# Moving the V bias's product with the output weights from the prologue into step 5 of group 0, and group 0's residuals into step 7

## The chip, the cores and the metric

The kernel runs on one core of a Trainium2 chip. The metric is the device time of one execution in microseconds (us). The core's engines work side by side and synchronise by semaphores: TensorE (PE in the profile, its weight loads PEld), VectorE (DVE), ScalarE (ACT), GpSimd (POOL) and SyncE (SP, which here only issues DMAs).

## The reference

`x` has 64 graphs of 128 nodes with 512 features; `adj` is a 0/1 mask of 128 x 128 for each graph. The kernel computes one masked attention layer with 16 heads of 32, a residual and a layernorm, all in float32:

```
q, k, v = heads(x @ Wq + bq), heads(x @ Wk + bk), heads(x @ Wv + bv)
scores  = q @ k.T / sqrt(32), set to -inf where adj == 0
out     = softmax(scores) @ v
y       = x + out @ Wo + bo
return (y - mean(y)) / sqrt(var(y) + 1e-5)
```

## The kernel before, in words

To keep float32 accuracy at 16-bit matmul speed, each operand is split into a high and a low float16 part, and each product is made of three (the scores: four) matmuls. ACT writes the high part of a result out of PSUM, DVE the low part.

**Work.** The 64 graphs go in 32 groups of two. A group has 8 steps, numbered s = 0 to 7; step s handles the attention of one block of 4 heads of one graph (unit (g, s)). In each step PE also runs one "bank", a product that fills one PSUM bank. The order is `TASKS`: Q0, Q1, K0, K1, V0, Y0, V1, Y1. The Q, K and V banks are those of the next group; Y0 and Y1 are the output products of the two graphs of the group before. Group 0 has no group before it, so in its steps 5 and 7 PE runs no bank.

**PE, step s of group g:** the bank; then `attend` for the unit three steps back (probabilities times V); then `scores` for the unit of the next step. `scores(g, s+1)` waits until DVE's `masked_max` of the unit before is done. A bank from step 2 on waits until DVE has written the low part of the bank two steps before (the two PSUM banks `proj_ps` take turns).

**DVE, step s:** `masked_max(g, s)` (four fused instructions, score plus mask and its maximum), `low_part_probs` of the unit before (128x512, tile `p_pair`), the low part of the bank of step s-1, `head_norm` of the unit four steps back (a reciprocal and a product), and in some steps more: the next group's mask in step 5, the residual sum and the moments (`y_and_moments`).

**ACT, step s:** the high part of the bank of step s-1, `exponentials(g, s)` (four instructions), `high_part_probs(g, s)`, and in steps 2 and 5 the high part of the x of two groups on.

**POOL** has no tie to the steps except its waits. Its queue holds, in program order, the residuals (`x_res = x_in + b_out`, one for each graph, 128x512), the low part of x two groups on (`low_part_x`) and the last normalisation.

**SP** issues loads, DMA transposes of `p_pair` and of the attention output, and stores. The load of x for group g+1 is issued in step 1 of group g and waits for both residuals of group g-1 (`res_made`).

**b_out.** As softmax rows sum to one, the V bias adds bv @ Wo to every row of the output. PE makes this row once, on all 128 partitions, from four float32 matmuls of 128x512 (`b_v_wide` times the raw Wo, which stays in `w_land`). DVE adds bo to it (L564), and POOL adds the sum `b_out` to x in each residual. In the kernel before, PE makes the product at the end of its prologue (L742 to L747), into the second `av_ps` bank, ahead of `scores(0, 0, 0)`; DVE adds bo in step 1 of group 0; POOL waits for that ahead of its first residual (L350); and the second `attend` waits for it too, as it writes the same bank (L714).

Of the kernel before, what the change touches and what calls it, by code (L numbers as in the profile page):

```python
# [18 lines left out]
GB = 2  # L19
# [3 lines left out]
def build_program(nc, x_rows, x_cols, adj, w_dram, b_cols, bo, out):  # L23
# [8 lines left out]
    KC = D // P  # L32
# [15 lines left out]
    Q, K, V, Y = "q", "k", "v", "y"  # L48
# [10 lines left out]
    def split_no(g, kind, i):  # L59

        return g * N_SPLIT + RANK[kind, i]

    def bank_of(kind, i, prologue=False):
        if prologue:
            return RANK[kind, i] % NB
        return TASKS.index((kind, i)) % NB
# [26 lines left out]
    def at_least(g, n):  # L93
        return not isinstance(g, int) or g >= n
# [23 lines left out]
    with ExitStack() as ctx:  # L118
# [14 lines left out]
        b_v_wide = sb("b_v_wide", [P, KC, P], F32)  # L133
# [6 lines left out]
        w_raw = {"q": w_land[0], "k": w_land[1], "v": x_res[:].rearrange("p i b d -> p (i b) d"), "o": w_land[0]}  # L140
# [31 lines left out]
        score_ps = [ps(f"score_ps{j}", [P, HC, S], F32) for j in range(HC)]  # L172
        proj_ps = [ps(f"proj_ps{i}", [P, D], F32) for i in range(NB)]
        av_ps = [ps(f"av_ps{i}", [P, D], F32) for i in range(2)]
        b_out_ps = av_ps[1]
        av_view = [a[:, 0:HC * AS].rearrange("p (h c) -> p h c", h=HC) for a in av_ps]

        xT_loaded = sem("xT_loaded")
# [2 lines left out]
        w_loaded = {n: [sem(f"w{n}_loaded{c}") for c in range(KC if n == "q" else 1)] for n in "qkvo"}  # L181
# [10 lines left out]
        bias_made = sem("bias_made")  # L192
# [127 lines left out]
        @block.gpsimd  # L320
        def _(pool):
            def residual(g, b, par, k):
                pool.wait_ge(x_loaded[par], 16 * dma_round(g, k))
                if at_least(g, 2):

                    pool.wait_ge(y_summed, batch(g - 2, b) + 1)
                pool.tensor_tensor(x_res[:, par, b], x_in[par][:, b], b_out[:], ALU.add).then_inc(res_made, 1)  # L327

            def normalize(g, b):
                n = batch(g, b)  # L330
                pool.wait_ge(moments_done, n + 1)
                pool.sem_inc(gpsimd_goes, 1)
                pool.tensor_scalar(minus_mean[b][:], moments[b][:, 0:1], -1.0, 0.0, ALU.mult,  # L333
                                   ALU.add).then_inc(ln_small, 1)
                pool.tensor_scalar(var_eps[b][:], moments[b][:, 1:2], 1.0, EPS, ALU.mult,
                                   ALU.add).then_inc(ln_small, 1)
                pool.wait_ge(ln_small, n * 3 + 2)
                pool.tensor_tensor(inv_std[b][:], var_eps[b][:], minus_half[:], ALU.pow).then_inc(ln_small, 1)
                pool.wait_ge(ln_small, n * 3 + 3)
                pool.sem_inc(gpsimd_goes, 1)  # L340
                pool.tensor_scalar(y[b][:], y[b][:], minus_mean[b][:], inv_std[b][:], ALU.add,
                                   ALU.mult).then_inc(ln_done, 1)

            def group(g, par, k):
                for s in range(SLOTS):
                    if s == 1 and at_least(g, 2):
                        normalize(g - 2, 1)
                    if s == 2:
                        if not at_least(g, 1):
                            pool.wait_ge(b_out_made, 1)  # L350
                        residual(g, 0, par, k)
                    if s == 4:
                        residual(g, 1, par, k)
                    if s in (3, 6) and has_x_next2(g):
                        low_part_x(pool, g + 2, (s - 3) // 3, par)
                    if s == 7 and at_least(g, 1):
                        normalize(g - 1, 0)

            pool.memset(minus_half[:], -0.5).then_inc(const_made, 1)
            pool.memset(masked_out[:], MASKED).then_inc(const_made, 1)  # L360
            pool.wait_ge(const_made, 2)
            all_groups(pool, group)
            normalize(LAST - 1, 1)
            normalize(LAST, 0)
            normalize(LAST, 1)
# [94 lines left out]
        def _(dve):  # L460
# [82 lines left out]
            def group(g, par, k):  # L543
                nxt = 1 - par
                for s in range(SLOTS):
                    masked_max(g, s, par)
                    before, slot = back(g, s, 1)
                    if exists(before):
                        low_part_probs(before, slot)
                    if s > 0 and TASKS[s - 1][0] != Y and has_next(g):  # L550
                        low_part_bank(g + 1, *TASKS[s - 1], nxt)
                    if s in (2, 4) and at_least(g, 1):
                        low_part_attn(g - 1, s // 4)
                    before, slot = back(g, s, LAG + 1)
                    if exists(before):
                        head_norm(before, slot)
                    if s == 0 and at_least(g, 2):
                        y_and_moments(g - 2, 1, par)
                    if s == 6 and at_least(g, 1):
                        y_and_moments(g - 1, 0, nxt)  # L560
                    if s == 1 and not at_least(g, 1):
                        dve.wait_ge(b_out_mm, 1)
                        dve.wait_ge(bo_loaded, 16)
                        dve.tensor_tensor(b_out[:], b_out_ps[:], b_out[:], ALU.add).then_inc(b_out_made, 1)  # L564
                    if s == 5 and has_next(g):
                        make_mask(g + 1, nxt, k + par)
# [41 lines left out]
        def _(pe):  # L608
            def mm(dst, lhsT, rhs, first, last):
                return pe.matmul(dst, lhsT, rhs, start=first, stop=last)  # L610
# [36 lines left out]
            def y_bank(g, b):  # L647
# [7 lines left out]
                    ins = mm(dst[:], aT[b][:, KC + ki], w_hi["o"][:, ki], False, ki == KC - 1)  # L655
                ins.then_inc(y_mm, 1)

            def step_bank(g, s, par):

                kind, i = TASKS[s]  # L660
                nxt = 1 - par
                if kind == Y:
                    if not at_least(g, 1):
                        return
                    if i == 1:
                        pe.wait_ge(y_summed, batch(g - 1, 0) + 1)
                    elif has_next(g):
                        pe.wait_ge(split_out, split_no(g + 1, K, 1) + 1)
                    else:
                        pe.wait_ge(y_summed, batch(g - 2, 1) + 1)  # L670
                    y_bank(g - 1, i)
                    return
                if not has_next(g):
                    return
                if s == 0:
                    pe.wait_ge(x_lo_done, x_half_no(g + 2, 0))
                if s >= 2:
                    pe.wait_ge(split_out, split_no(g + 1, *TASKS[s - 2]) + 1)
                elif not at_least(g, 1):

                    pe.wait_ge(split_out, split_no(g, V, s) + 1)
                elif s == 0:
                    pe.wait_ge(split_out, split_no(g, V, 1) + 1)
                elif at_least(g, 2):
                    pe.wait_ge(y_summed, batch(g - 2, 1) + 1)
                else:
                    pe.wait_ge(split_out, split_no(g, K, 1) + 1)
                split_bank(g + 1, kind, i, nxt)

            def scores(g, s, par):  # L690
# [14 lines left out]
            def attend(g, s, par):  # L705
                u = unit(g, s)
                b, c = s // KC, s % KC
                pe.wait_ge(p_turned[s % NT], 16 * turn_round(g, s))

                wait(pe, norm_done, u - 1)  # L710
                if c == 0:
                    pe.wait_ge(split_out, split_no(g, V, b) + 1)
                if isinstance(g, int) and u == 1:
                    pe.wait_ge(b_out_made, 1)  # L714
                for j in range(HC):
                    h = HC * c + j
                    o = av_view[s % 2][:, j, 0:AC]
                    mm(o, pT[s % NT][:, j], v_parts[par][:, b, h, V_HI:VC], True, False)
                    mm(o, pT[s % NT][:, HC + j], v_parts[par][:, b, h, V_HI:VC], False, False)
                    ins = mm(o[:, 0:DH], pT[s % NT][:, j], v_parts[par][:, b, h, V_LO:V_LO + DH], False, True)  # L720
                ins.then_inc(av_done, 1)
# [17 lines left out]
            for kind, i in RANK:  # L739
                if kind != Q:  # L740
                    pe.wait_ge(split_out, split_no(0, kind, i) - 1)
                split_bank(0, kind, i, 0, fresh=i == 0, prologue=True)  # L742
            pe.wait_ge(w_loaded["o"][0], 16)
            pe.wait_ge(bias_made, 2)
            for ki in range(KC):
                ins = mm(b_out_ps[:], b_v_wide[:, ki], w_raw["o"][:, ki], ki == 0, ki == KC - 1)
            ins.then_inc(b_out_mm, 1)  # L747
            scores(0, 0, 0)
            all_groups(pe, group)
            attend(LAST, SLOTS - 3, LAST % 2)  # L750
# [39 lines left out]
```

## Time and profile before

| | |
|---|---|
| median of 3 runs | 910.06 us (909.27 to 911.1) |
| the profiled execution | 910.95 us |
| its span, first to last instruction | 909.2 us |
| TensorE busy | 870.0 us, 96% of the span |
| VectorE busy | 809.6 us, 89% |
| ScalarE busy | 689.1 us, 76% |
| GpSimd busy | 273.0 us, 30% |
| mean granted TensorE clock | 0.986 of full speed |

Times in the trace count from the start of the span. Busy time is a sum over records, and records of matmuls overlap, so a busy PE is not PE at its peak. An engine's idle time costs something only where the next thing that the kernel's end depends on is waiting for it.

### The profile page before, as it was taken

How to read it: one execution, taken by the hardware profiler on the slowest of the kernel's cores; microseconds unless marked ns; L12 is line 12 of the kernel's file. 1: busy time of each engine (PE TensorE's matmuls, PEld its weight loads, DVE VectorE, ACT ScalarE, POOL GpSimd, SP SyncE). 2: the span in 40 equal slices, each digit the busy share in tenths (PEclk: the TensorE clock that was granted, in tenths of full speed). 3: DMA queues.
4: the chain of work that ended last, by engine and by line, in shares of the span. 5: the costliest groups of instructions: out<-in, count | busy, mean ns of one | idle time of the engine just before them, and what ended most of it. 6: DMA issues, size and time to landing. Idle time of an engine off the chain costs nothing.

```text
span 909.2 us, 34909 instructions
## 1 busy us (share of the span) xinstructions
PE 870.0 (96%) x11784; PEld 606.9 (67%) x11784; DVE 809.6 (89%) x3449; ACT 689.1 (76%) x1745; POOL 273.0 (30%) x386
## 2 busy tenths in 40 slices
PE   6989999999999999999999999999999999999954
PEld 4666667777666777666777666777766677766632
DVE  5789899989899999999999999998989999999984
ACT  5787788777787887777877778877778788777761
POOL 0122233332323333323333223333232333322222
PEclk9999999999999999999999999999999999999967
DMA  8277887876678877678877677787667887667863
GB/s 301 60 148 135 140 175 172 179 160 151 129 166 179 176 161 148 149 143 176 179 167 169 125 151 168 172 178 167 142 137 159 179 177 161 149 148 149 149 140 93
DMA packets 362287, 143.33 MB, mean 158 GB/s; under 512 B 340752, under 2 KB 344848, under 8 KB 361872
## 3 DMA queue, kind: packets, MB, share of 16 engines
q1 hardware_dynamic: 362256, 142.93, 73.3%
q8 instruction: 18, 0.29, 0.1%
q14 instruction: 13, 0.11, 0.0%
HBM read 42.21 MB, written 16.78 MB: 65 GB/s over the span
## 4 chain that ended last, share of the span: by engine, by line
PE 71%; DVE 21%; issue 4%; DMA 2%; DVEq 1%; ACT 0%; SPq 0%; POOL 0%; POOLq 0%; ACTq 0%
PE proj_ps L610 57%; PE score_ps L610 7%; PE av_ps L610 6%; DVE masked L497 6%; DVE p_pair L484 5%; DVE stats L526 3%; DVE y L523 3%; DVE qT_lo L477 1%; DVE v_parts L470 1%; DMA pT<-p_pair 1%; DVE minus_max L497 1%; DVE inv_sum L506 1%; DMA w_land<-weights 1%; DVE attn L511 0%; DMA aT<-a_pair 0%
## 5 line engine op out<-in xcount | busy, mean ns | idle before, releaser
L412 ACT ACTIVATE probs<-masked,minus_max 128x128 f32<-128x128 f32 x1024 | 326.9, 391 | 170.3 <-DVE minus_max L497 165.9
L497 DVE CUSTOM_DVE_ANT_0 masked<-score_ps,mask 128x128 f32<-128x128 f32 x1024 | 236.9, 287 | 48.2 <-PE score_ps L610 29.8
L484 DVE SCALAR_TENSOR_TENSOR p_pair<-probs,p_pair 128x512 f16<-128x512 f32 x256 | 196.6, 768 | 1.3 <-ACT p_pair L422 1.1
L422 ACT ACTIVATE p_pair<-probs 128x512 f16<-128x512 f32 x256 | 161.3, 630 | 13.3
L610 PE MATMUL proj_ps<-wo_hi,aT 128*128 128x512 f16 x512 | 166.4, 387 | 2.4 <-DMA aT<-a_pair 1.5
L230 POOL TENSOR_TENSOR xT_lo<-xT_raw,xT_hi 128x512 f16<-128x512 f32 x60 | 70.0, 1166 | 309.3 <-ACT xT_hi L375 309.3
L610 PE MATMUL proj_ps<-xT_hi,wq_hi 128*128 128x256 f16 x512 | 141.3, 276 | 11.3 <-DVE wq_lo L578 7.9
L610 PE MATMUL proj_ps<-xT_hi,wk_hi 128*128 128x256 f16 x512 | 140.3, 274 | 2.6 <-DVE qT_lo L477 2.4
L610 PE MATMUL proj_ps<-xT_lo,wq_hi 128*128 128x256 f16 x512 | 140.7, 275 | 0.0
L610 PE MATMUL proj_ps<-xT_hi,wq_lo 128*128 128x256 f16 x512 | 140.7, 275 | 0.0
L610 PE MATMUL proj_ps<-xT_hi,wk_lo 128*128 128x256 f16 x512 | 139.7, 273 | 0.0
L610 PE MATMUL proj_ps<-xT_lo,wk_hi 128*128 128x256 f16 x512 | 139.6, 273 | 0.0
L610 PEld LDWEIGHTS av_ps<-v_parts,pT 128*128 128x128 f16 x3072 | 113.6, 96 | 38.0 <-DMA pT<-p_pair 4.8
L610 PE MATMUL av_ps<-v_parts,pT 128*128 128x33 f16 (+1 forms) x3072 | 117.0, 178 | 4.3 <-DMA pT<-p_pair 4.1
L327 POOL TENSOR_TENSOR x_res<-x_in,b_out 128x512 f32<-128x512 f32 x64 | 95.1, 1487 | 35.4 <-DVE b_out L564 35.4
L610 PE MATMUL proj_ps<-wo_lo,aT 128*128 128x512 f16 x256 | 98.8, 386 | 0.0
L610 PE MATMUL proj_ps<-wv_hi,xT_hi 128*128 128x512 f16 x256 | 97.8, 382 | 0.8 <-DVE v_parts L470 0.8
L610 PE MATMUL proj_ps<-wv_lo,xT_hi 128*128 128x512 f16 x256 | 97.2, 380 | 0.0
L610 PE MATMUL proj_ps<-wv_hi,xT_lo 128*128 128x512 f16 x256 | 97.1, 379 | 0.0
L610 PEld LDWEIGHTS proj_ps<-wo_hi,aT 128*128 128x128 f16 x512 | 50.7, 99 | 64.0 <-issue 3.8
L333 POOL TENSOR_SCALAR minus_mean<-moments 128x1 f32<-128x1 f32 x64 | 12.2, 190 | 264.1 <-DVE moments L531 264.1
L497 DVE DVE_READ_ACCUMULATOR2_ANT minus_max<- 128x1 f32 x1024 | 85.0, 83 | 0.0
(58 smaller groups left out, 1523.0 us busy)
## 6 DMA issues: line engine op xcount, KB each, us to landing
xT_raw<-x_cols SPq DMA_DIRECT2D x32, 512.0 KB, 4.3
x_in<-x_rows SPq DMA_DIRECT2D x32, 512.0 KB, 5.0
out<-y SPq DMA_DIRECT2D x64, 256.0 KB, 2.6
adj_in<-adj SPq DMA_DIRECT2D x32, 128.0 KB, 2.4
pT<-p_pair SPq DMA_TRANSPOSE x256, 3.1
w_land<-weights SPq DMA_DIRECT2D x2, 1024.0 KB, 7.7
w_land<-weights SPq DMA_DIRECT2D x4, 256.0 KB, 5.5
x_res<-weights SPq DMA_DIRECT2D x1, 1024.0 KB, 9.6
```

What stands on the lines that cost most here:

```text
L230: eng.tensor_tensor(xT_lo[par][:, half], xT_raw[:, half], xT_hi[par][:, half], ALU.subtract).then_inc(x_lo_done, 1)
L327: pool.tensor_tensor(x_res[:, par, b], x_in[par][:, b], b_out[:], ALU.add).then_inc(res_made, 1)
L333: pool.tensor_scalar(minus_mean[b][:], moments[b][:, 0:1], -1.0, 0.0, ALU.mult, ALU.add).then_inc(ln_small, 1)
L412: ins = act.activation(probs[s % 2][:, j * S:(j + 1) * S], masked[s % 2][:, j], ACT.Exp, bias=minus_max[s % 2][:, j:j + 1], scale=-1.0)
L422: act.activation(p_pair[s % NT][:, 0:HW], probs[s % 2][:], ACT.Copy, scale=P_UP).then_inc(p_hi_done, 1)
L470: dve.tensor_tensor(v_parts[par][:, i, :, V_LO:V_LO + DH], src[:].rearrange("p (h d) -> p h d", h=HEADS), v_parts[par][:, i, :, V_HI:V_HI ...
L477: ins = dve.scalar_tensor_tensor(out=part[kind, "lo"][par][:, m, :], in0=src[:, c * TOK:(c + 1) * TOK], scalar=b_qk_up[:, row, m:m + 1], i ...
L484: dve.scalar_tensor_tensor(out=p_pair[s % NT][:, HW:2 * HW], in0=probs[s % 2][:], scalar=P_UP, in1=p_pair[s % NT][:, 0:HW], op0=ALU.mult, ...
L497: ins = dve.tensor_tensor_reduce(masked[s % 2][:, j], score_ps[j][:, s % HC], mask[par][:, s // KC], -EXP_SCALE, 3.0e38, ALU.add, ALU.min, ...
L523: dve.scalar_tensor_tensor(out=y[b][:], in0=proj_ps[y_bank_of(g, b)][:], scalar=1.0 / (UP * UP), in1=x_res[:, par, b], op0=ALU.mult, op1=A ...
L526: dve.bn_stats(stats[b][:], y[b][:]).then_inc(stats_done, 1)
L610: return pe.matmul(dst, lhsT, rhs, start=first, stop=last)
```

## The change

Five edits:

- PE makes the product no longer in the prologue but in step 5 of group 0, in place of the absent Y0 bank, ahead of that step's `attend` and `scores` (`b_out_bank`). It waits there for the low part of the K1 bank.
- The product's PSUM bank is `proj_ps[1]`, the bank of Y0 (and K1), and no longer the second `av_ps`. The wait in the second `attend` is gone.
- DVE adds bo in step 6 of group 0, no longer in step 1.
- PE's Q1 bank in step 1 of group 1 waits for `b_out_made` (it writes the same PSUM bank) instead of the low part of K1.
- POOL makes both residuals of group 0 at its step 7, behind both `low_part_x` of group 2, no longer in steps 2 and 4. Other groups keep theirs.

```
-        b_out_ps = av_ps[1]
+        b_out_ps = proj_ps[bank_of(Y, 0)]
...
-                    if s == 2:
-                        if not at_least(g, 1):
-                            pool.wait_ge(b_out_made, 1)
-                        residual(g, 0, par, k)
-                    if s == 4:
-                        residual(g, 1, par, k)
+                    if s in (2, 4) and at_least(g, 1):
+                        residual(g, s // 4, par, k)
...
+                    if s == 7 and not at_least(g, 1):
+                        pool.wait_ge(b_out_made, 1)
+                        for b in range(GB):
+                            residual(g, b, par, k)
...
-                    if s == 1 and not at_least(g, 1):
+                    if s == 6 and not at_least(g, 1):
                         dve.wait_ge(b_out_mm, 1)
                         dve.wait_ge(bo_loaded, 16)
...
+            def b_out_bank():
+                pe.wait_ge(split_out, split_no(1, K, 1) + 1)
+                pe.wait_ge(w_loaded["o"][0], 16)
+                pe.wait_ge(bias_made, 2)
+                for ki in range(KC):
+                    ins = mm(b_out_ps[:], b_v_wide[:, ki], w_raw["o"][:, ki], ki == 0, ki == KC - 1)
+                ins.then_inc(b_out_mm, 1)
...
                     if not at_least(g, 1):
+                        if i == 0:
+                            b_out_bank()
                         return
...
-                    pe.wait_ge(split_out, split_no(g, K, 1) + 1)
+                    pe.wait_ge(b_out_made, 1)
...
-                if isinstance(g, int) and u == 1:
-                    pe.wait_ge(b_out_made, 1)
...
-            pe.wait_ge(w_loaded["o"][0], 16)
-            pe.wait_ge(bias_made, 2)
-            for ki in range(KC):
-                ins = mm(b_out_ps[:], b_v_wide[:, ki], w_raw["o"][:, ki], ki == 0, ki == KC - 1)
-            ins.then_inc(b_out_mm, 1)
```

## Rows read from the trace of the kernel before

**Rows 1.** The page: the chain that ended last, by engine.
```profile
PE 71%; DVE 21%; issue 4%; DMA 2%; DVEq 1%; ACT 0%; SPq 0%; POOL 0%; POOLq 0%; ACTq 0%
```

**Rows 2.** The chain, 22 to 60 us: start, length, what.
```profile
46.05 0.29 DVE masked L497
...
54.15 2.78 PE proj_ps L610 x24
```

**Rows 3.** The timeline of PE, group 0: start, length, idle before in brackets.
```profile
25.97 3.60 PE L610 MATMUL av_ps<-w_land,b_v_wide 128*128 128x512 f32 x8
...
29.50 0.24 PE L610 MATMUL score_ps<-kT_hi,qT_hi 32*128 32x128 f16 x4
...
32.56 0.23 PE L610 MATMUL score_ps<-kT_hi,qT_hi 32*128 32x128 f16 x4
...
45.42 0.24 PE L610 MATMUL score_ps<-kT_hi,qT_hi 32*128 32x128 f16 x4
...
45.75 0.47 PE L610 MATMUL av_ps<-v_parts,pT 128*128 128x33 f16 x12
...
47.04 0.23 PE L610 MATMUL score_ps<-kT_hi,qT_hi 32*128 32x128 f16 x4 [0.82 <-DVE minus_max L497]
...
48.25 0.39 PE L610 MATMUL proj_ps<-wv_hi,xT_hi 128*128 128x512 f16 x1 [0.80 <-DVE v_parts L470]
...
50.85 0.46 PE L610 MATMUL av_ps<-v_parts,pT 128*128 128x33 f16 x12
...
51.23 0.24 PE L610 MATMUL score_ps<-kT_hi,qT_hi 32*128 32x128 f16 x4
```

**Rows 4.** The timeline of DVE and ACT, 27 to 36 us.
```profile
27.74 2.49 DVE L578 SCALAR_TENSOR_TENSOR wo_lo<-w_land,wo_hi 128x512 f16<-128x512 f32 x4
30.15 0.28 DVE L497 CUSTOM_DVE_ANT_0 masked<-score_ps,mask 128x128 f32<-128x128 f32 x1
...
30.99 0.08 DVE L497 DVE_READ_ACCUMULATOR2_ANT minus_max<- 128x1 f32 x1
...
32.95 0.82 ACT L402 ACTIVATE qT_hi<-proj_ps,b_qk_up 128x256 f16<-128x256 f32 x2
...
34.63 0.87 DVE L477 SCALAR_TENSOR_TENSOR qT_lo<-proj_ps,b_qk_up,qT_hi 128x256 f16<-128x256 f32 x2
35.41 0.68 DVE L564 TENSOR_TENSOR b_out<-av_ps,b_out 128x512 f32<-128x512 f32 x1
```

**Rows 5.** The timeline of POOL and of DVE beside it, 36 to 51 us.
```profile
36.24 1.27 POOL L327 TENSOR_TENSOR x_res<-x_in,b_out 128x512 f32<-128x512 f32 x1 [35.39 <-DVE b_out L564]
...
46.90 0.69 DVE L484 SCALAR_TENSOR_TENSOR p_pair<-probs,p_pair 128x512 f16<-128x512 f32 x1
...
49.56 1.16 POOL L230 TENSOR_TENSOR xT_lo<-xT_raw,xT_hi 128x512 f16<-128x512 f32 x1 [6.45 <-ACT xT_hi L375]
...
49.70 1.57 DVE L484 SCALAR_TENSOR_TENSOR p_pair<-probs,p_pair 128x512 f16<-128x512 f32 x1
...
50.67 1.72 POOL L327 TENSOR_TENSOR x_res<-x_in,b_out 128x512 f32<-128x512 f32 x1
```

**Rows 6.** Stretches: length, busy time by engine, then PEclk, DMA share, GB/s.
```profile
46.00:54.00 8.00, 4.87 (x93) 2.75 (x89) 7.69 (x35) 6.11 (x17) 2.83 (x2) 1.00 0.51 89
...
865.00:866.00 1.00, 0.54 (x24) 0.36 (x12) 0.97 (x4) 1.00 (x4) 0.00 (x0) 1.00 0.01 1
866.00:867.00 1.00, 0.00 (x0) 0.00 (x0) 0.96 (x2) 0.63 (x2) 0.00 (x0) 0.53 0.36 73
...
879.00:880.00 1.00, 1.00 (x5) 0.33 (x4) 0.92 (x3) 1.00 (x4) 0.00 (x0) 0.65 0.92 172
```

**Rows 7.** The timeline of PE, 868 to 877 us.
```profile
868.41 0.29 PE L610 MATMUL score_ps<-kT_hi,qT_hi 32*128 32x128 f16 x4 [2.87 <-DVE minus_max L497]
...
876.29 0.29 PE L610 MATMUL score_ps<-kT_hi,qT_hi 32*128 32x128 f16 x4 [0.80 <-DVE minus_max L497]
```

**Rows 8.** The timeline of SP's queue, 57 to 62 us.
```profile
60.78 0.58 SPq L238 DMA_DIRECT2D x_in<-x_rows  x1
```

## The prediction

> **What bounds the kernel now.** I read the page first. The chain of work that ended last lies on PE for 71% of the span and on DVE for 21% [rows 1], so a change counts where one of these two sets the pace, and I need the chain of the stretch that the change touches. The chain of 22 to 60 us shows it: PE holds it through the start of group 0, DVE takes it at 46.05 (step 5, with the first step that has no bank) and hands it back at 54.15, when PE starts the first bank of group 1 [rows 2]. PE then works without a pause to speak of, so I take the start of that bank, 54.15, as the mark: what it moves by, the end moves by.
>
> The timeline of PE gives the places. The product of b_v and Wo starts at 25.97, the next work (`scores(0,0)`) at 29.50, so it holds PE for 3.53 us. `scores` follow at 32.56 (unit 1), 45.42 (5), 47.04 (6) and 51.23 (7). In step 5 PE waits 0.82 us for DVE's maximum, in step 6 another 0.80 for V0's low part [rows 3]. The reader should see two things: 3.53 us go from a place where PE is the chain, and they come back in a place where PE's waits are 1.62 us long.
>
> **The change part by part.** I follow PE's clock through group 0.
>
> *Prologue.* Without the product `scores(0,0)` starts at 25.97 and Q0's bank, that much earlier too, ends at 29.0. But `scores(0,1)` waits for `masked_max(0,0)`, and DVE does not get to it sooner: it makes Wo's low part until 30.2 and starts the maximum at 30.15, straight behind, and ends it at 30.99 + 0.08 = 31.07 [rows 4]. (Q0's bank takes 2.73: a step of 32.56 - 29.50 = 3.06 less 0.33 for the scores.) With 0.06 to 0.15 for the semaphore I put `scores(0,1)` at 31.18, against 32.56: a gain of 1.38 of the 3.53. The other 2.15 become a wait of PE, some 2.0 us after the last matmul.
>
> *Steps 2 to 4.* K0's bank waits for Q0's low part, which used to be early enough. ACT's high part of Q0 stays at 32.95 to 33.77, since it stands behind the exponentials of unit 0, which depend on DVE's 31.07. DVE then needs 0.87 [rows 4]: done about 34.70 to 34.80, while PE would be ready at 31.18 + 3.06 + 0.33 = 34.57. That is 0.16 to 0.37 lost; I take 0.24. V0's bank waits for K0's low part, and here POOL comes in: `low_part_x` no longer stands behind a residual and meets DVE's `low_part_probs(0,2)`. By the same steps (an estimate) DVE wants to start it at 39.0, POOL, released by ACT, is busy from 38.8 to 39.9, K0's low part ends near 41.4 and PE is ready for V0 at 41.3: with the semaphore 0.16 lost, 0 if the two miss each other, 0.3 at most.
>
> The row for that meeting: a `low_part_probs` takes 0.69 alone; at 49.70 it started 0.14 after POOL's 1.16 us of `xT_lo` and took 1.57; POOL's next, the residual at 50.67, took 1.72 where one alone takes 1.27 [rows 5]. So these two operations don't overlap: each waits until the other is through.
>
> *Step 5.* The product runs at 3.53. From `scores(0,5)` to `scores(0,6)` there are then 45.75 - 45.42 = 0.33 for the scores, 3.53, and 51.23 - 50.85 = 0.38 for an `attend` [rows 3]: 4.24, where it was 1.62. So 2.62 are lost. In step 6 V1's bank then finds V0's low part ready and starts 0.33 after the scores, where it started 1.21 after: 0.88 come back. DVE, which had the chain here, is now ahead of PE: it adds bo (0.68 [rows 4]) between maximum 6 and maximum 7, while PE is in V1's bank; without that cover it would cost its 0.68.
>
> The sum up to `scores(0,7)`: -1.38 + 0.24 + 0.16 + 2.62 - 0.88 = +0.76.
>
> *Step 7.* Call the start of `masked_max(0,6)` T. DVE is through with it after 0.85 (30.15 to 30.99 [rows 4]), with `low_part_probs` after another 0.60 (0.69 less the overlap with the next instruction), with `head_norm` after 0.41 (an estimate for two small instructions); the sum with bo takes 0.68, so POOL starts the residuals at T + 2.54 + 0.15 = T + 2.69 (0.15 is the gap from DVE's 35.41 + 0.68 to POOL's 36.24 [rows 4, 5]). They are two of 1.27, and group 1's first residual right behind, which waits for nothing either: POOL is busy without a gap from T + 2.69 to about T + 6.5. `masked_max(0,7)` starts at T + 3.31 (V1's bank and `attend`, 51.23 - 48.25 = 2.98, and 0.33 [rows 3]) and ends for the next instruction at T + 4.16; then `low_part_probs(0,6)` has to start, and the second residual holds it from T + 3.94 to T + 5.13. Lost: 0.95. Bounds: 0 if POOL starts 0.25 later and DVE gets in first, 1.27 if it comes right behind the residual's start. V1's low part stands behind it on DVE, and the mark waits for that. So the mark moves by 0.76 + 0.95 = +1.71.
>
> The wait moved into POOL's queue hits nothing else: behind it stands group 1's first residual, needed in step 6 of that group, and SP's load of x for group 2, issued at 60.78 [rows 8], needs both residuals of group 0, which end near 55. Q1's new wait in group 1 is for a sum that is ready over 3 us before. The removed wait of the second `attend` released nothing late. All these cost nothing.
>
> *The clock of PE.* The change makes two new waits of PE: 2.0 us ahead of `scores(0,1)`, and about 1.9 us ahead of the mark (with only 0.33 of scores in the 0.9 + 1.9 us behind the last `attend`). The trace shows the granted clock fall from 2.4 to 1.2 GHz in such a wait, near the end: PE was busy for 0.54 of 865 to 866, stopped, and the clock fell in 866 to 867 [rows 6], in the first half of a wait of 2.87 us that ended at 868.41 [rows 7]. It did not fall in 46 to 54, where PE is busy for 4.87 of 8 us and its waits are of 0.8 [rows 3, 6]. When work came back at 876.29 [rows 7], the clock was down until some 0.65 into 879 to 880 [rows 6], 3.4 us. At half the clock 3.4 us of banks lose 1.7. The first wait hides the 0.24 and 0.16 above behind that loss, so a fall there costs 1.3 more, one ahead of the mark 1.7. Bounds: nothing, and both (3.0). The new waits are nearer to the 2.87 than to the 0.8; as the one row with a fall does not tell how often such a wait has one, I take one of the two, 1.3.
>
> [...]
>
> *The sum.* -1.38 + 0.40 + 1.74 + 0.95 + 1.3 = +3.0. Against its own execution: span 909.2 + 3.0 = 912.2, and 1.75 around it (910.95 - 909.2) make 913.95. That execution lies 0.89 above the median of the runs, 910.06; I move the median by the same 3.0, to **913.1**.
>
> **The rivals.**
>
> *No fall of the clock.* For it: no fall in 46 to 54 [rows 6]. Against it: the fall at 866, early in its wait [rows 6, 7]. Time: 910.06 + 1.71 = 911.8.
>
> *POOL misses DVE in step 7* (the mechanism on the not-slower side). It decides at 0.25 us: if the first residual starts that much later against `masked_max(0,7)`, `low_part_probs(0,6)` gets in ahead of the second residual and waits for nothing. For it: the distance is small, and the first operation of its kind on POOL may start late. Against it: a lag of 0.15 in the row. PE's last wait shrinks to 0.95 then, so a fall is less likely too. Time: 910.06 + 0.76 = 910.8; with a fall ahead of `scores(0,1)`, 912.1.
>
> *Both falls.* 910.06 + 1.71 + 3.0 = 914.8. For it: the second wait is as long as the first and emptier.
>
> *The product is hidden.* If DVE, not PE, still set steps 5 to 7, PE's 3.53 would lie in its waits, and the 1.38 of the prologue would remain: 910.06 - 1.38 + 0.40 = 909.1. It needs waits of 3.53; steps 5 and 6 have 1.62, and those of step 7 lie behind the product's effect. If executions of before also had the clock fall in 46 to 54, and the product kept it up, this could reach 909.1 - 1.7 = 907.4.
>
> **How the numbers follow.** The forecast, one fall and the meeting in step 7: 0.34. The meeting without a fall: 0.22. No meeting and no fall 0.12, no meeting and a fall 0.08. Both falls 0.14. Hidden 0.10. A measurement of this kernel tells about 0.2% from no change, 1.8 us: below 908.2 and above 911.9. Slower are the forecast, both falls, the fall without the meeting, and 0.09 of the meeting alone, whose 911.8 lies on the line with bounds on either side: 0.34 + 0.14 + 0.08 + 0.09 = 0.65. Same are the other 0.13 of it, no meeting 0.12 and half of hidden 0.05: 0.30. Faster: 0.05. The range goes from 910.4, under the case without meeting or fall, to 915.2, over that with both; it leaves out hidden and the longer spells at the low clock.
>
> **What the profile after would show.** Right: `scores(0,1)` near 31.2; the product at 44.8 for 3.5; `scores(0,7)` near 52.0; a `low_part_probs` of about 1.6 us beside residuals near 54; the mark near 55.9; PEclk of 0.5 for some us behind 31 or 55. Wrong: `scores(0,7)` before 51.2 (hidden), the mark under 55.0 (no meeting), a full clock throughout. What would make it wrong as a whole: a change of the rhythm of the later groups, in which POOL, DVE and the transposes meet in another phase than before; the mark would then not carry to the end.

## The result, and the profile after

| | before | after |
|---|---|---|
| median, first comparison (8 executions each) | 910.29 us (909.26 to 911.89) | 913.02 us (912.18 to 914.99) |
| ratio, with its 95% interval | | 1.0032 (1.002 to 1.0043) |
| the profiled execution, span | 909.2 us | 911.2 us |
| median, second comparison (35 and 12 executions) | 912.65 us | 913.04 us |
| ratio, second comparison | | 1.0014 (1.000 to 1.0027) |

The changed kernel takes longer, by 0.32% where 913.1 us was forecast. The second comparison, with more executions, gives less than half of that: the changed kernel's median is the same, and the kernel before takes 2.4 us longer. Both have to be explained. (A ratio here is worked out from all executions of both kernels; it is not exactly the quotient of the two medians.)

The page of the changed kernel, chain by engine, is that of [rows 1]:

```profile
PE 71%; DVE 21%; issue 4%; DVEq 1%; DMA 1%; ACT 1%; SPq 0%; POOL 0%; POOLq 0%
```

Its chain of 22 to 62 us (start, length, what), beside [rows 2]:

```profile
30.96 0.20 DVE masked L497
...
33.77 0.73 ACT qT_hi L402 x2
...
35.47 2.79 PE proj_ps L610 x24
...
45.49 3.63 PE proj_ps L610 x8
...
54.24 1.41 DVE p_pair L484
55.65 0.61 DVE v_parts L470
56.26 0.14 issue
56.39 2.78 PE proj_ps L610 x24
```

At the start of group 0 the chain is now DVE's and ACT's (PE waits for the first maximum, then for Q0's low part), in step 5 it is the product, and at the end a `low_part_probs` of twice its length. The mark, the first bank of group 1, has gone from 54.15 to 56.39.

Not all of these 2.24 us are the change's. The high part of V1, which ACT writes as soon as the last bank of the prologue is through, starts 0.73 later in this execution, before any line that was changed runs. One line of the timeline of ACT, kernel before:

```profile
26.17 0.60 ACT L393 ACTIVATE v_parts<-proj_ps 128x512 f16<-128x512 f32 x1 [1.99 <-PE proj_ps L610]
```

and after:

```profile
26.90 0.60 ACT L393 ACTIVATE v_parts<-proj_ps 128x512 f16<-128x512 f32 x1 [1.99 <-PE proj_ps L610]
```

Over all traces of this study, of any kernel, this moment lies between 25.42 and 26.90, so I count from it. From V1's high part to the mark it is 54.15 - 26.17 = 27.98 before and 56.39 - 26.90 = 29.49 after: **+1.51** by the change.

What follows the mark I split at the mask of the last group, which DVE makes in step 5 of the group before it. Kernel before, then after:

```profile
856.25 0.41 DVE L538 SCALAR_TENSOR_TENSOR mask<-adj_in,masked_out 128x256 f32<-128x256 int32 x1
```

```profile
857.99 0.42 DVE L538 SCALAR_TENSOR_TENSOR mask<-adj_in,masked_out 128x256 f32<-128x256 int32 x1
```

From the mark to this mask it is 802.10 before and 801.60 after, and from there to the end of the span 52.95 and 53.21. So the 2.0 us between the two spans are 0.73 of the start, 1.51 of group 0, -0.50 of the groups between and 0.26 of the end. In the -0.50 the kernel before loses about 0.5 in group 2, which the trace of e1, the same kernel, does not (801.57 from mark to mask).

The timeline of PE after, beside [rows 3]:

```profile
31.86 0.23 PE L610 MATMUL score_ps<-kT_hi,qT_hi 32*128 32x128 f16 x4 [1.94 <-DVE minus_max L497]
...
34.92 0.23 PE L610 MATMUL score_ps<-kT_hi,qT_hi 32*128 32x128 f16 x4
...
38.19 0.23 PE L610 MATMUL score_ps<-kT_hi,qT_hi 32*128 32x128 f16 x4
...
45.08 0.23 PE L610 MATMUL score_ps<-kT_hi,qT_hi 32*128 32x128 f16 x4
...
45.42 3.70 PE L610 MATMUL proj_ps<-w_land,b_v_wide 128*128 128x512 f32 x8
...
49.34 0.23 PE L610 MATMUL score_ps<-kT_hi,qT_hi 32*128 32x128 f16 x4
...
52.66 0.23 PE L610 MATMUL score_ps<-kT_hi,qT_hi 32*128 32x128 f16 x4
...
56.39 0.27 PE L610 MATMUL proj_ps<-xT_hi,wq_hi 128*128 128x256 f16 x1 [1.60 <-DVE v_parts L470]
```

The two new waits are there, 1.94 us ahead of `scores(0,1)` and 1.60 ahead of the mark. The timeline of POOL after, beside [rows 5]:

```profile
39.55 1.16 POOL L230 TENSOR_TENSOR xT_lo<-xT_raw,xT_hi 128x512 f16<-128x512 f32 x1 [38.70 <-ACT xT_hi L375]
...
52.61 4.16 POOL L327 TENSOR_TENSOR x_res<-x_in,b_out 128x512 f32<-128x512 f32 x3 [2.23 <-DVE b_out L564]
```

and that of DVE:

```profile
39.68 1.57 DVE L484 SCALAR_TENSOR_TENSOR p_pair<-probs,p_pair 128x512 f16<-128x512 f32 x1
...
50.83 0.69 DVE L484 SCALAR_TENSOR_TENSOR p_pair<-probs,p_pair 128x512 f16<-128x512 f32 x1
...
54.16 1.49 DVE L484 SCALAR_TENSOR_TENSOR p_pair<-probs,p_pair 128x512 f16<-128x512 f32 x1
```

Both meetings took place: units 2 and 6's `low_part_probs` (39.68 and 54.16) are long because POOL came first. In this execution the granted clock stays at full in both waits. That is one of the prediction's signs of being wrong, and the 911.2 can't tell what a fall costs.

### The profile page after: what moved, and what is told of

Read it like the earlier page. It is cut to its first block, busy times and chain, and to the rows that moved or that the text cites. A ratio compares the mean times of both kernels' runs of the same rounds, so it can differ in the third digit from the quotient of the medians.

```text
span 911.2 us, 34909 instructions
## 1 busy us (share of the span) xinstructions
PE 871.9 (96%) x11784; PEld 607.1 (67%) x11784; DVE 811.1 (89%) x3449; ACT 689.2 (76%) x1745; POOL 272.4 (30%) x386
## 4 chain that ended last, share of the span: by engine, by line
PE 71%; DVE 21%; issue 4%; DVEq 1%; DMA 1%; ACT 1%; SPq 0%; POOL 0%; POOLq 0%
PE proj_ps L610 58%; PE score_ps L610 7%; PE av_ps L610 6%; DVE masked L497 6%; DVE p_pair L484 5%; DVE y L523 3%; DVE stats L526 2%; DVE qT_lo L477 1%; DVE v_parts L470 1%; DVE minus_max L497 1%; DMA w_land<-weights 1%; DVE inv_sum L506 1%; DMA aT<-a_pair 0%; DVE attn L511 0%; DVEq L495 0%
```

## The experiments

Twelve kernels were run. For all of them two things are given: the median with its ratio to the kernel before on the same chip, and, from the trace, the time from V1's high part to the mark. Of each execution the mean granted clock is known, too, and a fall in group 0 lowers it. I count those under 0.9855 (0.986 and more on one side, 0.985 and less on the other). The falls of the last groups, which every trace has, are in the mean as well, and their length varies. The last 51 us of the changed kernel's first trace, and of e12, a trace of the kernel before (length, busy time by engine, then PEclk, DMA share, GB/s):

```profile
860.20:911.20 51.00, 29.78 (x366) 14.81 (x363) 33.61 (x134) 21.17 (x55) 13.08 (x26) 0.73 0.50 109
```

```profile
856.00:907.00 51.00, 28.52 (x380) 15.08 (x372) 34.86 (x142) 21.57 (x55) 13.07 (x26) 0.76 0.55 114
```

The first has a mean clock of 0.985 without any fall in group 0, from its end alone; e12 has 0.987. So 0.985 does not tell where a fall lies. The last column counts only 0.984 and less, which in this study no trace without a fall in group 0 has (e2 has 0.981 and e5 0.984, both with falls in group 0).

| kernel | median us | ratio to before | V1's high part to the mark | executions under 0.9855 | at 0.984 or less |
|---|---|---|---|---|---|
| e1 before again | 912.99 | 1.0009 (0.9994 to 1.0024) | 27.99 | 8 of 12 | 5 |
| e2 after again | 913.04 | 1.0014 (1.000 to 1.0027) | 30.73 | 6 of 12 | 5 |
| e3 residuals wait | 912.24 | 1.0001 (0.9988 to 1.0014) | 28.69 | 4 of 12 | 4 |
| e4 after, waits filled | 912.37 | 1.0000 (0.9987 to 1.0012) | 29.50 | 0 of 12 | 0 |
| e5 after, no product | 912.96 | 1.0016 (1.0004 to 1.0028) | 27.70 | 11 of 12 | 2 |
| e6 residuals alone | 912.42 | 1.0009 (0.9994 to 1.0024) | 28.75 | 6 of 12 | 5 |
| e7 product spread | 910.13 | 0.9983 (0.9971 to 0.9996) | 27.19 | 3 of 12 | 0 |
| e8 after, Wo low later | 911.13 | 0.9996 (0.9985 to 1.0008) | 27.37 | 7 of 12 | 5 |
| e9 before, waits filled | 910.23 | 0.9981 (0.997 to 0.9993) | 28.00 | 0 of 12 | 0 |
| e10 spread, Wo low later | 907.62 | 0.9949 (0.9935 to 0.9964) | 25.05 | 0 of 6 | 0 |
| e11 before, Wo low later | 911.07 | 0.9995 (0.998 to 1.001) | 28.22 | 5 of 12 | 3 |
| e12 before, one trace | 908.76 | | 28.00 | 0 of 1 | 0 |

The kernel before, beside them on three chips, is under 0.9855 in 21 of 35, 14 of 35 and 12 of 23 executions, and at 0.984 or less in 8, 8 and 9. The median spans of those under 0.9855 are 911.4, 911.45 and 911.5 us, those of the others 908.15, 908.6 and 909.1: a difference of 2.4 to 3.2. Not all of it need be group 0's: two executions of this kernel without a fall in group 0, its first trace and e12, differ by 2.2 (909.2 and 907.0), and 1.41 of that lies behind the mask of the last group, which e12 makes here:

```profile
855.46 0.41 DVE L538 SCALAR_TENSOR_TENSOR mask<-adj_in,masked_out 128x256 f32<-128x256 int32 x1
```

**e1 and e2, both kernels again.** No edit.

> The kernel before once more, for the spread of its own executions. Places theory (the loss is made in group 0, place by place, and the start of the span varies by chance): the ratio to itself is 1.000 within 0.1%, spans between 907.5 and 910 us, and the end of V1's bank in the prologue lies anywhere from 25.9 to 26.8. Clock theory (falls of the clock make a part of the loss): every execution of this kernel has a mean clock of 0.986 to 0.988, and none falls below.

> The changed kernel once more. Places theory: +1.5 us from scores(0,1) to the first bank of group 1, in this trace as in the first one, and a median 1.5 to 2 us over the kernel before; the 0.7 us of the first trace's prologue is chance and is not there again. Clock theory: the median is 2.7 us over, and some executions, of a mean clock under 0.984, are 1.5 us or more longer than the rest. Start theory (the change itself makes the prologue later): V1's bank ends near 26.9 again.

The start theory is out: V1's high part starts at 26.04 in the new trace of the changed kernel, earlier than in the first trace of the kernel before. On the kernel before both other theories were wrong: 8 of its 12 executions are under 0.9855, where the clock theory gave it none, and the spans reach 912.6 us, where the places theory had 910. On the changed kernel both missed the median, 0.4 over the kernel before where they had 1.5 to 2 and 2.7; the mark in the trace of e2 is later by more than the places theory's 1.5, and that trace happens to be one with a low clock. Its stretches (length, busy time by engine, then PEclk, DMA share, GB/s):

```profile
30.00:31.00 1.00, 0.00 (x1) 0.01 (x3) 0.94 (x9) 0.03 (x1) 0.00 (x0) 1.00 0.00 0
31.00:32.00 1.00, 1.00 (x22) 0.84 (x23) 0.39 (x3) 1.00 (x4) 0.00 (x0) 0.96 0.00 0
32.00:33.00 1.00, 1.00 (x7) 0.69 (x6) 0.59 (x7) 0.97 (x3) 0.00 (x0) 0.50 0.00 0
...
35.00:36.00 1.00, 1.00 (x22) 0.62 (x19) 0.00 (x0) 0.63 (x2) 0.00 (x0) 0.84 0.95 186
...
55.00:56.00 1.00, 0.17 (x12) 0.00 (x0) 1.00 (x2) 0.97 (x5) 1.00 (x2) 0.90 0.00 0
56.00:57.00 1.00, 0.23 (x2) 0.20 (x3) 0.97 (x4) 0.59 (x1) 1.00 (x1) 0.50 0.00 0
...
61.00:62.00 1.00, 1.00 (x10) 0.73 (x9) 0.00 (x0) 0.00 (x0) 0.00 (x0) 0.50 0.45 78
62.00:63.00 1.00, 1.00 (x31) 0.84 (x29) 0.00 (x0) 0.84 (x2) 0.00 (x0) 0.68 0.99 268
```

Both falls are there, each behind one of the two waits. The first one (31.9 to 35.3) takes the time to the mark from 29.49 to 30.73: 1.24 us. The second holds from 55.8 to 62.6, with PE at work from 56.77. What it costs is read from the mask of group 2, in the changed kernel's first trace and in this one:

```profile
75.89 0.42 DVE L538 SCALAR_TENSOR_TENSOR mask<-adj_in,masked_out 128x256 f32<-128x256 int32 x1
```

```profile
78.94 0.41 DVE L538 SCALAR_TENSOR_TENSOR mask<-adj_in,masked_out 128x256 f32<-128x256 int32 x1
```

It comes 75.89 - 56.39 = 19.50 behind the mark there and 78.94 - 56.77 = 22.17 here: 2.67 us. The span is only 1.6 longer than that of the first trace, since this execution starts 0.86 earlier and its end takes 1.4 less.

**e3, POOL's residuals behind `low_part_probs(0,6)`.**

```
                         pool.wait_ge(b_out_made, 1)
+                        pool.wait_ge(p_lo_done, unit(0, 6) + 1)
                         for b in range(GB):
```

> The changed kernel, with one more wait of POOL: the residuals of group 0 start only when low_part_probs(0,6) is done. Lock theory (a residual holds DVE's low_part_probs(0,6) in step 7): this instruction falls from 1.49 to 0.69 us, the first bank of group 1 starts 0.8 to 0.9 earlier, and the kernel is 0.8 us shorter than the changed one, about 1 us over the kernel before. Rival (the mark waits for something else, V1's high part or the maximum): the instruction is shorter but the bank starts where it did, and the time stays.

The timeline of DVE in step 7 of this kernel (its lines are numbered one higher):

```profile
53.14 0.69 DVE L485 SCALAR_TENSOR_TENSOR p_pair<-probs,p_pair 128x512 f16<-128x512 f32 x1
```

and that of PE at the mark:

```profile
54.57 0.27 PE L611 MATMUL proj_ps<-xT_hi,wq_hi 128*128 128x256 f16 x1 [0.80 <-DVE v_parts L471]
```

The instruction is back at 0.69, PE's wait has gone from 1.60 to 0.80, and the mark comes 29.49 - 28.69 = 0.80 earlier: the lock theory, to the hundredth. The medians (912.24 here, 913.04 in e2) differ by as much, but their spread is too wide to show it; against the kernel before, which was expected to be about 1 us shorter, it came out level (1.0001).

**e4, the changed kernel with its waits filled.**

```
+                    if s == 0 and not at_least(g, 1):
+                        fill(av_ps[0], 8)
...
+                            if not at_least(g, 1):
+                                pe.wait_ge(b_out_made, 1)
+                                fill(proj_ps[bank_of(Y, 0)], 7)
```

> The changed kernel, with matmuls whose results nobody reads in PE's two new waits: 8 of 128x512 (1.73 us) behind Q0's bank in step 0, 7 (1.51 us) behind scores(1,0) in step 7. Clock theory: no execution is 1.5 us or more over the rest any more, the mean clock is 0.986 or more in all, and the median falls by 0.5 to 1.5 us against the changed kernel. Places theory: the same median within 0.3 us, since the waits were there anyway; only the rare long executions go.

The mark is where it was (29.50), and no execution of 12 has a low mean clock any more, against 6 of 12 beside it: the falls come from these two waits. At 0.984 or less it is 0 of 12 against 5 of 12. The longest execution is 913.44, where the changed kernel had 915.2. The median falls by 0.7.

**e5, without the product.** The kernel leaves out the V bias's product with Wo and adds bo to what K1's bank left in PSUM, so it serves for its times alone.

```
-                for ki in range(KC):
-                    ins = mm(b_out_ps[:], b_v_wide[:, ki], w_raw["o"][:, ki], ki == 0, ki == KC - 1)
-                ins.then_inc(b_out_mm, 1)
...
-                        dve.wait_ge(b_out_mm, 1)
```

> The changed kernel without the product: PE's four float32 matmuls are left out, and DVE adds bo to what K1's bank left in PSUM, so b_out is not the reference's. Places theory: PE's 3.5 us in step 5 had only 1.6 us of waits to hide in, so scores(0,7) comes 1.5 to 1.8 us earlier than in the changed kernel and the time falls by 1 to 1.8 us, to within 0.5 us of the kernel before. Rival (the product is hidden in step 5, and the loss is POOL's and the clock's): the time falls by less than 0.5 us.

The trace does what the places theory says, 29.49 - 27.70 = 1.79 to the mark. The time does not: 912.96, and longer than the kernel before. Without the product PE stands idle in steps 5 to 7, and its stretches show what that does:

```profile
52.00:54.00 2.00, 0.46 (x17) 0.35 (x18) 1.97 (x6) 1.79 (x5) 2.00 (x2) 0.93 0.50 94
54.00:56.00 2.00, 2.00 (x10) 1.37 (x11) 2.00 (x10) 1.59 (x5) 1.55 (x2) 0.50 0.68 131
56.00:58.00 2.00, 2.00 (x16) 1.54 (x14) 0.48 (x3) 1.07 (x3) 0.00 (x0) 0.72 0.45 64
```

The clock falls just as the mark's bank begins, and 11 of 12 executions are under the line, the highest share of all kernels (9 of them at 0.985, which does not tell where the fall lies). In this trace the fall costs 1.54: the next scores start 4.55 behind the mark, where the changed kernel's start 3.01 behind. I had not seen this: the product in step 5 also keeps PE busy there. The clock is not the whole loss, though. Another 2.1 us are gone by 128 us, at full clock, with waits of PE such as this one:

```profile
99.11 0.47 PE L609 MATMUL av_ps<-v_parts,pT 128*128 128x33 f16 x12 [0.64 <-DMA pT<-p_pair]
```

Why the transposes come later there was not tested, and the one execution with a mean clock of 0.986 takes 912.91, as long as the others.

**e6, the residuals alone.** The kernel before, with the second half of the change.

```
+                    if s == 7 and not at_least(g, 1):
+                        pool.wait_ge(b_out_made, 1)
+                        for b in range(GB):
+                            residual(g, b, par, k)
```

> The kernel before with one part of the change alone: group 0's two residuals at POOL's step 7, the product still in the prologue. Lock theory: POOL has three residuals of 1.27 us behind its second low_part_x, from 50.7 to 54.6, one of them meets low_part_probs(0,6) at 52.7, which becomes longer by 0.3 to 1.2 us, and the kernel is 0.3 to 1.2 us longer than before. Rival (POOL's order costs nothing, all is PE's): within 0.2 us of the kernel before.

The timeline of POOL in this kernel:

```profile
50.01 4.62 POOL L327 TENSOR_TENSOR x_res<-x_in,b_out 128x512 f32<-128x512 f32 x3
```

that of DVE in step 7:

```profile
52.05 1.45 DVE L484 SCALAR_TENSOR_TENSOR p_pair<-probs,p_pair 128x512 f16<-128x512 f32 x1
```

and that of PE at the mark:

```profile
54.25 0.27 PE L610 MATMUL proj_ps<-xT_hi,wq_hi 128*128 128x256 f16 x1 [1.56 <-DVE v_parts L470]
```

The meeting comes with this half of the change alone: 28.75 against 27.98, +0.77. The timed ratio, 1.0009, is too wide to tell this from nothing.

**e7, the product in four parts.** One matmul each behind the `attend` of step 5, ahead of V1, behind the `attend` of step 7 and behind `scores(1,0)`.

```
+                    if s == 6 and not at_least(g, 1):
+                        b_out_part(1)
                     step_bank(g, s, par)
...
+                    if s in (5, 7) and not at_least(g, 1):
+                        b_out_part(s - 5)
...
                             scores(g + 1, 0, nxt)
+                            if not at_least(g, 1):
+                                b_out_part(3)
```

> The changed kernel with the product cut into its four matmuls of 0.88 us: one behind the attend of step 5, one ahead of V1's bank in step 6, one behind the attend of step 7, one behind scores(1,0); DVE adds bo in step 0 of group 1. Places theory: each lies in a wait of PE of 0.7 to 0.9 us, so step 5 costs nothing, the prologue's gain of 1.4 less 0.4 stays, and the time is 0 to 1 us under the kernel before, 2 to 3 us under the changed one. Rival (DVE's chain of steps 5 to 7 sets the pace, its sum with bo and POOL's residuals included): within 0.5 us of the changed kernel.

PE's timeline, each part between two pieces of work that used to be apart by as much:

```profile
45.63 1.10 PE L610 MATMUL proj_ps<-w_land,b_v_wide 128*128 128x512 f32 x2
47.00 1.13 PE L610 MATMUL proj_ps<-w_land,b_v_wide 128*128 128x512 f32 x2
51.65 1.10 PE L610 MATMUL proj_ps<-w_land,b_v_wide 128*128 128x512 f32 x2
53.02 1.13 PE L610 MATMUL proj_ps<-w_land,b_v_wide 128*128 128x512 f32 x2
53.98 0.27 PE L610 MATMUL proj_ps<-xT_hi,wq_hi 128*128 128x256 f16 x1
```

The mark comes 0.79 earlier than before (27.19), and there is no wait ahead of it. The kernel is 0.17% shorter than the kernel before, by the ratio.

**e8 and e11, Wo's low part later**, in the changed kernel and in the kernel before: DVE's four instructions move from the prologue to steps 0 to 3.

```
                 for c in range(KC):
+                    if n != "o":
+                        low_part_w(n, c)
...
+                    if s < KC and not at_least(g, 1):
+                        low_part_w("o", s)
```

> The changed kernel with the low part of Wo (four DVE instructions of 0.69 us) out of DVE's prologue, one in each of steps 0 to 3 of group 0. Places theory: DVE reaches masked_max(0,0) 2.4 us earlier, scores(0,1) no longer waits, the prologue's gain grows from 1.4 to 3.5 us, and the time falls by 1 to 2.1 us against the changed kernel, to about the kernel before. Rival (ACT, busy with Wo's high part until 28.8, or the banks' low parts bind instead): the time falls by less than 0.7 us.

> The kernel before, with only Wo's low part moved out of DVE's prologue into steps 0 to 3. Places theory: the product holds PE until 29.5 all the same, so scores(0,1) comes no earlier and the time is that of the kernel before within 0.3 us; DVE's gain is worth something only with the product gone. Rival (DVE alone sets the start of group 0): 1 to 2 us shorter.

In e8 `scores(0,1)` starts at 28.58, without a wait, 2.96 behind V1's high part, where it was 4.96 in the changed kernel. The mark gains 29.49 - 27.37 = 2.12 against it and 0.61 against the kernel before; the timed ratio, 0.9996, doesn't resolve the latter. Its seven executions with a low mean clock are only 0.3 longer in the median than the other five (spans of 909.4 and 909.1), which was not followed up. In e11 the same move is worth nothing: 28.22, +0.24 to the mark, and a ratio of 0.9995. So it is DVE's work on Wo that kept the prologue's gain at 1.4, and it binds only with the product gone.

**e9, the kernel before with its waits filled**, and **e12**, one more trace of the kernel before.

```
+                    if s == 6:
+                        fill(g, 3)
                     step_bank(g, s, par)
...
+                    if s in (5, 7):
+                        fill(g, 3)
...
                             scores(g + 1, 0, nxt)
+                            fill(g, 3)
```

> The kernel before, with 12 matmuls of 128x512 whose results nobody reads, three in each of PE's four waits of steps 5 to 7 (0.65 us in waits of 0.7 to 0.9). Half of the executions of the kernel before have a mean clock under 0.9855 and are 3 us longer. Clock theory (these executions have a fall in the waits of steps 5 to 7): with the waits filled none is left, and the median is 1 to 2.5 us under the kernel before on a chip where half of its executions are long. Rival (the long executions come from elsewhere, the start or the end): as many long ones as before, and the same median.

> The kernel before, one look for its trace. If this execution has a mean clock under 0.9855: clock theory says that PEclk is 0.5 for 3 to 7 us somewhere between 46 and 65 us, and that the mask of group 4 comes 2 to 3 us later than in the trace of 908.9 us. Rival: the clock is full there and low elsewhere. If the mean clock is 0.986 or more it says nothing.

Twelve matmuls that nobody reads make the kernel before 0.19% shorter by the ratio (medians 910.23 and 912.57 us), with the mark where it was (28.00): none of 12 executions is under 0.9855, against 12 of 23 beside it (0 against 9 at 0.984 or less). So what lowers the mean clock of the kernel before comes from the waits of steps 5 to 7. That it is a fall of the clock in group 0 is inferred from this: the three traces of the kernel before (the first, e1, e12) hold none there.

**e10, e7 and e8 together.**

> The changed kernel with the product in four parts, each in a wait of steps 5 to 7, and with Wo's low part in steps 0 to 3. Places theory: the two gains add up in part, scores(0,1) 3.4 us earlier than in the kernel before and nothing given back in step 5; DVE's own work sets steps 5 to 7, so of 1.4 + 2.0 us some 2 to 3 us arrive at the first bank of group 1: 1.5 to 3 us under the kernel before, under each of the two alone. Rival (DVE, with Wo's low part added to steps 0 to 3, is already full there): no better than the spread product alone, 0.8 us under the kernel before in the trace.

PE's timeline: `scores(0,0)`, `scores(0,1)` and the mark.

```profile
25.32 0.23 PE L616 MATMUL score_ps<-kT_hi,qT_hi 32*128 32x128 f16 x4
...
28.38 0.23 PE L616 MATMUL score_ps<-kT_hi,qT_hi 32*128 32x128 f16 x4
...
50.47 0.27 PE L616 MATMUL proj_ps<-xT_hi,wq_hi 128*128 128x256 f16 x1
```

The mark lies 25.05 behind V1's high part (25.42), 2.93 earlier than before, and no execution has a low mean clock. 907.62 us, 0.51% under the kernel before (0.9935 to 0.9964): the shortest of all, under both the kernel before and the changed one. These 4.6 us by the ratio (4.95 by the medians) are more than the 2.93. The rest has the size of the falls that it no longer has (2.4 us in half of the executions), but its six executions are also 3.65 under those of the kernel before that have no low clock (spans of 905.45 and 909.1), so falls alone don't explain it.

## Why the prediction was right, and where it was not

**The places were right.** From V1's high part on, term by term, predicted and then measured:

- `scores(0,1)`: -1.38; measured 31.86 - 26.90 = 4.96 against 32.56 - 26.17 = 6.39, -1.43. The cause, DVE's low part of Wo, is shown by e8 and e11.
- K0 and V0 later: 0.24 and 0.16; a step from `scores(0,2)` to `scores(0,3)` takes 38.19 - 34.92 = 3.27 where it took 3.06, so 0.21, and V0 starts 0.23 late, behind a `low_part_probs` that met `xT_lo` as predicted.
- Step 5: 4.24 from scores to scores; measured 49.34 - 45.08 = 4.26. Up to `scores(0,7)`: +0.76 predicted, measured 52.66 - 26.90 = 25.76 against 51.23 - 26.17 = 25.06, +0.70. e5 and e7 show both sides of it: 1.79 gained without the product, 2.30 with the product cut to fit the waits.
- Step 7: +0.95; measured three ways, 0.80 (1.49 instead of 0.69), 0.80 (e3) and 0.77 (e6). The Trainium skill (SBUF — State Buffer, SBUF: two separate sides) calls it an exclusive lock of a pair of ports that DVE and GpSimd share, held for a whole instruction; the trace agrees, as `low_part_probs` ends at 55.65, 0.55 behind the end of the second residual (53.84 + 1.26 = 55.10), where it takes 0.69 alone.

The sum, +1.71 to the mark, measured +1.51, carries through the later groups to within 0.5: from the mark to the mask of the last group it is 801.60 after, and 801.44 (e12), 801.57 (e1) and 802.10 before.

**The clock was right as a mechanism and wrong in the balance.** The two falls are where the prediction put them, shown by e2 and e4; the first costs 1.24 (1.3 predicted), the second holds for 6.8 us rather than 3.4 and costs 2.67 (1.7 predicted). The step that failed is "It did not fall in 46 to 54", as a statement on the kernel before: it holds for its three traces, but 25 of 93 other executions have a mean clock of 0.984 or less, 22 more have 0.985, and e9 takes the low ones away by filling the waits of steps 5 to 7. So the 1.3 should have stood on both sides; the prediction names this possibility only inside its rival "hidden". The changed kernel has 7 of 20 executions at 0.984 or less, and two at 0.985, of which its first trace, without a fall in group 0, is one.

That the forecast of 913.1 met 913.02 is therefore partly luck. The 1.3 for one fall was not what filled it: five of the changed kernel's eight executions there have a mean clock of 0.987, and its trace is without a fall. Of the 2.7 us between the medians some 1.5 are from the places. The rest was not traced; the kernel before's eight times there (909.26 to 911.89) are shorter than in the second comparison. Their mean clocks are not all on record, so it stays open how many falls they hold. In the second comparison the change costs 2.0 us among executions of 0.986 and more (medians of 912.18 and 910.21) and 1.4 among those below, and the ratio, 1.0014, depends on how many of each kind a comparison holds.

What stays open: why executions without falls differ by 2.0 rather than 1.5. The start (V1's high part lies between 25.42 and 26.90) and the end (51.5 to 53.1 us behind the last mask in three traces of the kernel before) vary by enough for it, but this was not shown. Nor is it shown how much of the 2.4 to 3.2 between the two kinds of executions of the kernel before is a fall in group 0.

**The rivals.** No fall (the first trace of the changed kernel) and both falls (e2's) are not cases of the kernel but kinds of its executions. POOL missing DVE did not occur in either trace of the changed kernel (1.49 in both). The product is hidden only if it is cut into pieces that fit the waits, e7.

## What to carry to other kernels

Work taken off an engine's path gains only up to the next wait, and work put into idle time is free only as far as each single wait reaches: 3.5 us in one piece cost 2.6 at its place in step 5, where with four pieces of 0.88 the mark came 0.79 earlier than before. Before believing in a TensorE wait of 1 to 2 us as free room, look at the clock in more than one execution: a kernel's times can fall into two kinds, one profile shows one of them, and a few matmuls that nobody reads, put in the wait, may be worth more than the work saved. A mean clock over a whole execution doesn't say where it was low; the stretches of a trace do. An elementwise operation moved on GpSimd has to be checked against the VectorE instructions that it may now meet: here `low_part_probs` took 0.69 us alone and 1.45 to 1.57 behind one.

## What the runs showed of the hardware that was not expected

- The granted clock can fall when TensorE is already back at work: in e2 it went to 0.5 at about 31.9, in a microsecond in which PE was busy throughout, and came back at 35.3.
- In e2, a fall in the second wait lasted 6.8 us (55.8 to 62.6), though PE had no pause from 56.77 on.
- Matmuls that nobody reads, 1.7 and 1.5 us in all in e4, 2.6 in e9, left none of 24 executions with a mean clock under 0.9855, and with the useful ones of step 5 taken out (e5) 11 of 12 were under it, the traced one with a fall at 53.7.
- The end of the span, behind the mask of the last group, took between 51.5 and 53.1 us in three traces of one kernel, the granted clock at half for about half of it each time.
